# Small-row matmuls of an eight-layer kernel, with weights and moving operands of 128 partitions

### Which function is being tuned?

```python
def _L1_ffn_ref(x, sW1, sb1, sW2, sb2, rW1, rb1, rW2, rb2, gW, gb):
    ...
    weights = jax.nn.softmax(x @ gW + gb, axis=-1)
    topv, topi = jax.lax.top_k(weights, TOP_K)
    gated = (jax.nn.one_hot(topi, E_ROUTER, dtype=weights.dtype) * topv[..., None]).sum(axis=-2)
    router_out = _expert_stack(x, rW1, rb1, rW2, rb2)
    router_enc = jnp.einsum('ebtd,bte->btd', router_out, gated)
    return shared_enc + router_enc + x

def _L2_ffn_ref(x, Wr, Wg, Wu, Wd, Sg, Su, Sd):
    ...
    g = jax.nn.silu(jnp.einsum('th,ehd->etd', xt, Wg))
    u = jnp.einsum('th,ehd->etd', xt, Wu)
    out_all = jnp.einsum('etd,edh->eth', g * u, Wd)
    gathered = out_all[topk_idx, tok, :]
    out = jnp.sum(gathered * topk_w[..., None], axis=1).reshape(B, S, H)
    shared = jax.nn.silu(x @ Sg) * (x @ Su) @ Sd
    return out + shared
```

### What was edited?

The matmuls whose weights and moving operand had 48, 3 or 1 partitions get operands of 128 partitions, and the partitions beyond the used ones hold zeros. `gateT`, the selection `sel`, the similarity's bias row and its ones are cleared by GpSimd before their used rows are written, and semaphores order the clears ahead of the writes. The router's bias and the output bias come from DRAM as 128 rows. GpSimd copies 128 rows of `gateT` to float32 instead of 48. The `zeros` tile has 128 partitions instead of one.

```diff
-        self.zeros = ctx.enter_context(nc.sbuf_tensor("zeros", [1, GW], BF16))
+        self.zeros = ctx.enter_context(nc.sbuf_tensor("zeros", [P, GW], BF16))
...
-        pe.matmul(bank, self.ones_parts[0:self.PARTS, :], self.brow_parts[0][0:self.PARTS, :], start=False,
+        pe.matmul(bank, self.ones_parts, self.brow_parts[0], start=False,
                   stop=True).then_inc(net["p_sim"], 1)
...
             if i == 2:
+                act.wait_ge(net["tables_made"], 3)
                 act.activation(self.ones_parts[rows, :], net.ones[rows, :], ACT.Copy)
...
+        pool.wait_ge(net["out_ready"], ALL_NG)
+        pool.memset(self.bias_words, 0.0).then_inc(net["tables_made"], 1)
         pool.wait_ge(net["p_rest_row"], 3)
...
-                mm = pe.matmul(out, net.ones[0:1, :], b, start=False, stop=True)
+                mm = pe.matmul(out, net.ones, b, start=False, stop=True)
...
-        pe.matmul(bank, self.sel[0:48, e, :], self.gateT[0:48, g * GW:(g + 1) * GW], start=True, stop=True) \
+        pe.matmul(bank, self.sel[:, e, :], self.gateT[:, g * GW:(g + 1) * GW], start=True, stop=True) \
           .then_inc(self.net["gate_wide"], 1)
...
+        if g == 0:
+            act.wait_ge(net["gate_sel"], 3 * self.nth + 2)
         act.wait_ge(net["gate_turned"], self.done(g))
...
     def pool_sel(self, pool):
 
+        net = self.net
+        pool.memset(self.sel_words, 0.0).then_inc(net["gate_sel"], 1)
+        pool.memset(self.gateT_words, 0.0).then_inc(net["gate_sel"], 1)
+        pool.wait_ge(net["gate_sel"], 3 * self.nth + 2)
         pool.tensor_tensor(out=self.sel[0:48, :, :], in0=bc(self.net.pick[0:48, 0:self.experts], 2, P),
...
-            pe.matmul(bank[g % 2], self.b2[0:48, :], self.gateT32[0:48, g * GW:(g + 1) * GW], start=False, stop=True) \
+            pe.matmul(bank[g % 2], self.b2, self.gateT32[:, g * GW:(g + 1) * GW], start=False, stop=True) \
               .then_inc(net["out_ready"], 1)
...
-            pool.tensor_copy(self.gateT32[0:48, w], self.gates.gateT[0:48, w]).then_inc(net["e1_gateT32"], 1)
+            pool.tensor_copy(self.gateT32[:, w], self.gates.gateT[:, w]).then_inc(net["e1_gateT32"], 1)
...
-            pe.matmul(bank[g % 2], net.zeros[0:1, 0:P], net.zeros[0:1, :], start=False, stop=True) \
+            pe.matmul(bank[g % 2], net.zeros[:, 0:P], net.zeros[:, :], start=False, stop=True) \
               .then_inc(net["out_ready"], 1)
...
-    arr["e1_b2"] = np.concatenate([w[e1 + "rb2"], w[e1 + "sb2"]] * 3, axis=0)
-    arr["e1_gw"], arr["e1_gb"] = w[e1 + "gW"], w[e1 + "gb"].reshape(1, E1)
+    arr["e1_b2"] = np.concatenate([w[e1 + "rb2"], w[e1 + "sb2"]] * 3 + [np.zeros((P - 48, P), np.float32)], axis=0)
+    arr["e1_gw"] = w[e1 + "gW"]
+    arr["e1_gb"] = np.concatenate([w[e1 + "gb"].reshape(1, E1), np.zeros((P - 1, E1), np.float32)], axis=0)
```

More of the change, by code:

```diff
@@ L415, in dve, with pool @@
         net.norm_dve_rest(dve, ch, ALL_NG - 1)
-    def pool(self, pool, ch):
+    def pool(self, pool):
         pool.memset(self.net.zeros[:], 0.0).then_inc(self.net["tables_made"], 1)
@@ L490, in __init__ @@
         self.brow = a.take(512)
-        self.brow_sum = a.take(256).bitcast(BF16)
-        self.ones_parts = a.take(P // 2).bitcast(BF16)
+        self.bias_words = a.take(256 + P // 2)
+        self.brow_sum = self.bias_words[:, 0:256].bitcast(BF16)
+        self.ones_parts = self.bias_words[:, 256:].bitcast(BF16)
         self.top = a.take(PC, PTOP)
@@ L1412, in __init__ @@
         self.parts = a.take(NT * 24).bitcast(BF16).rearrange("p (t s e) -> p t s e", t=NT, s=3)
-        self.gateT = turned.take(TOK // 2).bitcast(BF16)
-        self.sel = turned.take(experts * P // 2).bitcast(BF16).rearrange("p (e d) -> p e d", e=experts)
+        self.gateT_words = turned.take(TOK // 2)
+        self.gateT = self.gateT_words.bitcast(BF16)
+        self.sel_words = turned.take(experts * P // 2)
+        self.sel = self.sel_words.bitcast(BF16).rearrange("p (e d) -> p e d", e=experts)
     def done(self, g):
@@ L1559, in pe @@
             if g == 0:
-                self.gates.pe_logits(pe, 0, xT, self.gw[:, 0:E1], self.gb[0:1, 0:E1])
+                self.gates.pe_logits(pe, 0, xT, self.gw[:, 0:E1], self.gb[:, 0:E1])
             for c in range(C1 + self.LAG):
@@ L1593, in pe @@
                     net.group_start(pe, 3, g + 1)
-                    self.gates.pe_logits(pe, g + 1, xT, self.gw[:, 0:E1], self.gb[0:1, 0:E1])
+                    self.gates.pe_logits(pe, g + 1, xT, self.gw[:, 0:E1], self.gb[:, 0:E1])
                 if g + 1 < NG and c == self.TURN:
@@ L1599, in pe @@
                         self.gates.pe_turn(pe, 0)
-                        pe.wait_ge(net["gate_sel"], 1)
+                        pe.wait_ge(net["gate_sel"], 3)
                     pe.wait_ge(net["gate_gateT"], self.gates.done(g))
@@ L2390, in pe @@
                         self.gates.pe_turn(pe, 0)
-                        pe.wait_ge(net["gate_sel"], 2)
+                        pe.wait_ge(net["gate_sel"], 6)
                     pe.wait_ge(net["gate_gateT"], self.gates.done(g))
@@ L2912, in _ @@
             loads3 = [(gelu.w1, "e1_w1"), (gelu.w2, "e1_w2"), (gelu.b1, "e1_b1"),
-                      (gelu.gw[:, 0:E1], "e1_gw"), (gelu.gb[0:1, 0:E1], "e1_gb"), (gelu.b2[0:48, :], "e1_b2")]
+                      (gelu.gw[:, 0:E1], "e1_gw"), (gelu.gb[:, 0:E1], "e1_gb"), (gelu.b2, "e1_b2")]
             loads5 = [(silu.wg, "e2_wg"), (silu.wu, "e2_wu"), (silu.wd, "e2_wd"), (silu.wr[:, 0:E2], "e2_wr")]
@@ L2968, in _ @@
         def _(pool):
-            ch = Chain(pool, net["pool_chain"])
             for layer in layers:
-                layer.pool(pool, ch)
+                layer.pool(pool)
 def constants():
```

### Where does the old version spend its time?

The page is one execution under the profiler, slowest core; times in us unless marked ns, Lnnn a source line. Parts: engine busy times, 40 slices in busy tenths (PEclk is TensorE's granted clock), DMA queues, the critical chain, the costliest instruction groups (busy, mean ns, idle before and its releaser), DMA issues.

```text
span 907.2 us, 11725 instructions; the slowest of 8 cores (898.2 to 907.2 us)
## 1 busy us (share of the span) xinstructions
PE 805.6 (89%) x4055; PEld 415.9 (46%) x4084; DVE 566.4 (62%) x1706; ACT 323.6 (36%) x669; POOL 294.9 (33%) x231
## 2 busy tenths in 40 slices
PE   5879888888979989899999998887899979999876
PEld 2447446666658434344433333344344334444343
DVE  0686699999986764752342365668888443632566
ACT  2243623343330011013343362354455753323223
POOL 0002267777764771841000500301000013434320
PEclk9999999999999999999999999989999998999989
DMA  8300600000000600003000042134022000000200
GB/s 245 67 0 1 203 1 2 1 1 2 1 1 1 199 1 0 1 1 120 1 0 1 4 78 31 27 68 65 2 69 90 1 2 0 0 1 0 74 20 6
DMA packets 16628, 31.56 MB, mean 35 GB/s; under 512 B 4926, under 2 KB 13486, under 8 KB 15150
## 3 DMA queue, kind: packets, MB, share of 16 engines
q1 hardware_dynamic: 15802, 30.72, 13.0%
q0 software_dynamic: 768, 0.10, 0.1%
HBM read 28.91 MB, written 1.70 MB: 34 GB/s over the span
## 4 chain that ended last, share of the span: by engine, by line
PE 59%; DVE 24%; issue 8%; POOL 5%; DMA 2%; ACT 2%; SPq 0%; POOLq 0%; DVEq 0%; ACTq 0%
PE banks L1566 6%; PE banks L1581 5%; DVE work L961 4%; PE banks L2365 4%; DVE late_weights L2206 3%; PE banks L2409 3%; PE banks L2366 3%; PE banks L2002 3%; PE banks L1980 3%; PE banks L1961 3%; PE banks L675 2%; PE banks L661 2%; DVE work L1028 2%; PE banks L1173 2%; PE banks L1209 2%
## 5 line engine op out<-in xcount | busy, mean ns | idle before, releaser
L1054 POOL TENSOR_TENSOR work<-work 128x1024 f32<-128x1024 f32 x62 | 119.4, 1957 | 54.3 <-DVE work L1032 38.9
L2206 DVE TENSOR_REDUCE late_weights<-banks 128x1 f32<-128x512 f32 (+3 forms) x192 | 94.9, 549 | 15.9 <-PE banks L1963 12.4
L2028 ACT ACTIVATE work<-banks 128x1024 f32<-128x1024 f32 (+3 forms) x96 | 73.5, 809 | 58.3 <-PE banks L1982 43.5
L961 DVE SCALAR_TENSOR_TENSOR work<-banks,work 128x1024 f32<-128x1024 f32 x64 | 76.7, 1213 | 15.9 <-PE banks L739 13.7
L1632 ACT ACTIVATE work<-banks,expert_weights 128x512 f32<-128x512 f32 x68 | 46.3, 685 | 93.1 <-PE banks L1566 93.1
L1566 PE MATMUL banks<-xT,expert_weights 128*128 128x512 f32 x136 | 75.1, 637 | 0.7 <-ACT work L1632 0.7
L243 POOL TENSOR_TENSOR rstd<-variance_eps,constants 128x4 f32<-128x4 f32 (+1 forms) x17 | 16.9, 996 | 180.1 <-DVE variance_eps L227 180.1
L2330 POOL DMA_DIRECT2D work<-late_weights x24 | 12.6, 530 | 178.8 <-DVE late_weights L2203 138.4
L675 PE MATMUL banks<-constants,work 128*128 128x128 f32 x512 | 67.6, 275 | 2.6 <-DVE expert_weights L975 2.6
L675 PEld LDWEIGHTS banks<-constants,work 128*128 128x128 f32 x512 | 59.9, 142 | 17.3 <-issue 7.0
L1961 PE MATMUL banks<-work 96*128 96x512 bf16 (+3 forms) x192 | 57.4, 336 | 7.4 <-DVE late_weights L2231 3.2
(11 more groups left out here) (349 smaller groups left out, 1555.9 us busy)
## 6 DMA issues: line engine op xcount, KB each, us to landing
expert_weights<-in_e_w SPq DMA_DIRECT2D x2, 2176.0 KB
late_weights<-in_t_tw SPq DMA_DIRECT2D x1, 2048.0 KB, 9.9
work<-split_q SPq DMA_DIRECT2D x32, 64.0 KB
expert_weights<-in_t_tw SPq DMA_DIRECT2D x1, 2048.0 KB, 8.6
work<-split_k SPq DMA_DIRECT2D x8, 192.0 KB
expert_weights<-in_e_wg SPq DMA_DIRECT2D x1, 1152.0 KB, 7.2
expert_weights<-in_e_wu SPq DMA_DIRECT2D x1, 1152.0 KB, 12.2
expert_weights<-in_e_wd SPq DMA_DIRECT2D x1, 1152.0 KB, 12.7
```

Of the source, the lines that this page charges most:

```text
L961: dve.scalar_tensor_tensor(out=weights, in0=net.pairs[(2, 0)[h % 2]][:, :], scalar=8.0, in1=weights, op0=ALU.is_gt, op1=ALU.mult).then_inc ...
L1054: return engine.tensor_tensor(out=e, in0=bc(fx[:, h, :], 2, PKEYS), in1=bc(ed[:, PH + h, :], 1, PKEYS), op=ALU.mult)
L2028: act.activation(self.e[:, n % 2, 2 * pair:2 * pair + 2, lo:GW], net.pairs[2 + pair][:, :].rearrange("p (q t) -> p q t", q=2)[:, :, lo:GW] ...
L2206: dve.reduce_max(self.m[:, r, 2 * it + half, h:h + 1], bank[:, 0:width], AX.X).then_inc(net["f_unit_read"], 1)
```

### How fast was the old version?

| what | value |
|---|---|
| time, median of 3 runs | 910.62 us (909.47 to 911.92) |
| span of the profiled execution, slowest core (core 2) | 907.2 us |
| spans of the 8 cores | 898.2 to 907.2 us |
| TensorE busy (matmul) | 805.6 us, 89% |
| TensorE weight loads | 415.9 us, 46% |
| VectorE / ScalarE / GpSimd busy | 566.4 / 323.6 / 294.9 us |
| chain that ended last | TensorE 59%, VectorE 24%, issue 8%, GpSimd 5% |

### What was expected?

TensorE was taken to set the time in the two expert layers; savings of 17.5 us less 3.5 us for waits and clock gave 14 us saved, so 896.5 us, between 892 and 904.

### What happened to the run time?

New time over old: 0.9824, so faster.

| | before | after |
|---|---|---|
| time, median | 910.62 us | 895.38 us |
| ratio to before, 95% interval | | 0.9824 (0.9809 to 0.9839) |
| span of the profiled execution | 907.2 us | 893.6 us |
| TensorE matmuls busy | 805.6 us, 89% | 795.3 us, 89% |
| weight loads busy | 415.9 us | 422.9 us |

The kernel became 15.2 us faster, 1.8%; the span of the profiled execution fell by 13.6 us. TensorE's busy share did not move. The two busy times of the matmuls are not quite alike: the profile before has 4055 matmul records beside 4084 weight loads, the profile after 4084 of both, so some records of before are missing.

What follows compares the result with a forecast made beforehand.

Steps and rivals of the forecast that it cites:

- The loss for each spread: Expert layers: about 0.31 us lost at each 48-row spread between two f32 pairs, about 0.1 us at each weight load.
- The loss comes from the differing number of rows: Weight loads around the spreads: exposed because row counts differ, not the type; 128 rows should hide them.
- 46 x 0.31 = 14.3 us for the spreads: Both expert layers: 30 + 16 gate spreads, each saving 0.31 us, together 14.3 us.
- The router biases at 16 x 0.1 us: Expert layers: 16 router biases filled to 128 rows save about 0.1 us each, 1.6 us.
- the output biases at 1.2 us: Expert layers: four output biases filled to 128 rows save 1.2 us.
- the zero matmuls: Two closing zero matmuls: filled to 128 rows, they save 0.4 us.
- 3.5 us taken off for waits and clock: Expert layers: a denser TensorE may wait more for operands and get a lower clock; 3.5 us deducted.
- The other side: Loads stay exposed, nothing gained; clock falls from 0.98 to 0.94 over some 270 us, ending near 921 us; slower 0.03.
- The GpSimd clears: Before the first spread: added clears cost GpSimd 2 to 3 us, but its selection ends at 420.1 us, spread at 427.5.
- the product-key layer's similarity biases: Eight similarity biases, up to 2.5 us, lie where TensorE waits for VectorE; nothing counted.

### Why the prediction came out right, and which of its terms did not

The forecast was 896.5 us (892 to 904) and the kernel took 895.38 us, from 910.62. **The main cause of the measured gain is that the 46 gate spreads (the matmuls that repeat an expert's gate over 128 partitions) no longer interrupt the run of 128-row matmuls: with 48 rows each cost 0.30 us at weight loads that no matmul covered.** With 64 rows in the spreads and the rest of the change kept the kernel took 904.1 us, with 65 rows 894.36 us: 9.7 us from this alone.

**The loss for each spread, right.** The prediction took 0.31 us from the pace of the matmuls around a spread. From the f32 matmul ahead of it to the second one behind it the kernel before shows 2.24 us and the changed kernel 1.94 us, so 0.30 us went. The spread stayed bf16 between f32 matmuls, so the loss was not one of the type, as the prediction had it. The Trainium skill, "TensorEngine Tiling (Array Packing)", section "Key Properties", says that changing the tiling mode drains TensorE. The trace agrees with that rule if a matmul of up to 64 rows counts as another mode, which the kernel never asks for and no run here shows by itself: with every 48-row spread issued twice, the second starts 0.22 us after the first, with its load covered, and only the steps from 128 to 48 rows and back are uncovered.

**"The loss comes from the differing number of rows", too wide.** 65 rows beside 128 cost nothing, 64 cost as much as 48 (2.23 us from pair to pair). The kernel before already held evidence against it: its 96-row matmuls in the forgetting attention follow 128-row ones without loss, as in these rows of weight loads, then of matmuls (the start comes first, then the length):

```profile
640.28 0.10 PEld L1982 LDWEIGHTS banks<-constants 128*128 128x128 bf16 x1
640.39 0.10 PEld L1961 LDWEIGHTS banks<-work 96*128 96x128 bf16 x1
640.44 0.10 PEld L1963 LDWEIGHTS banks<-constants 128*128 128x128 bf16 x1
...
640.39 0.22 PE L1982 MATMUL banks<-constants 128*128 128x128 bf16 x1
640.44 0.38 PE L1961 MATMUL banks<-work 96*128 96x512 bf16 x1
640.66 0.22 PE L1963 MATMUL banks<-constants 128*128 128x128 bf16 x1
```

The 96-row matmul starts 0.05 us behind one of 128 columns, and the next 0.22 us behind its own 512 columns: nothing is added on either side.

The same page of the Trainium skill, "TensorEngine Tiling (Array Packing)", section "Available Configurations", lists row tiles of 128, 64 and 32 rows; the step between 64 and 65 agrees with it. The filling up to 128 rows is thus more than is needed here, and costs nothing that shows: 65 and 128 rows have the same pace, 1.94 us.

**46 x 0.31 = 14.3 us for the spreads, too large as a share of the time.** With the 0.30 us measured it is 46 x 0.30 = 13.8 us. The spreads alone brought 10.7 us, and the step from 64 to 65 rows 9.7 us. In the SiLU stretch that holds 12 spreads nothing was lost: 85.9 us with 64 rows, 82.3 us with 65, 0.30 us for each. In the GELU layer the same step gave 161.2 to 153.45 us, 7.75 us for 30 spreads, 0.26 us for each. Two things took from the rest. Part became waiting (the GELU layer takes its tokens in two groups): in the second GELU group of the changed kernel TensorE idles for 6.8 us where it idled for 5.9 us before. And a lower clock takes from single cores: with only the spreads changed, the first GELU group ran at a granted clock of 0.95 to 0.98 on seven cores and took 0.8 to 2.5 us longer there than on the eighth, at 1.00. The rest of the gap between stages and whole time is not settled.

**The router biases at 16 x 0.1 us and the output biases at 1.2 us, counted wrongly.** An f32 matmul leaves two records in the profile, so the groups marked "x16" and "x4" are 8 router biases and two output biases. A router bias disturbed its own load and the next one: a bias and the router matmul behind it, each 0.32 us from start to start before, are 0.22 us each after, 0.2 us for each bias, and the two slips cancelled to 1.6 us, by luck. From the first router matmul to the first output bias, where the spreads had 128 rows in both, it took 70.5 us with one-row router biases and 68.9 us with 128-row ones (on two chips, at clock 1.00): 1.6 us. The output biases gave 0.4 and 0.2 us, 0.6 us instead of 1.2. With the spreads at 48 rows and the rest of the change kept the kernel took 903.9 us against 907.48, 3.6 us less, with an interval of 0.2 to 10.5 us; the sum of these terms and the zero matmuls (0.3 and 0.1 us) is 2.6 us.

**3.5 us taken off for waits and clock, too much.** The corrected terms make 13.8 + 1.6 + 0.6 + 0.4 = 16.4 us, and 15.2 us came, so only 1.2 us had to come off; that the terms ahead of it were 1.1 us too large made up for a part, by luck. The waits took 0.9 us in the second GELU group. The clock did not fall in the GELU layer but rose: the first group's gain of 6.8 us is 4.3 us from its 15 spreads (73.3 us with 64 rows, 69.0 us with 65, both at clock 1.00), 1.6 us from the router biases, and the 0.9 us left goes with the clock, 0.98 before on seven cores and 1.00 after. Whether the change raised it is not shown: it differed from core to core in the run with only the spreads changed. The way to the GELU layer was 1.85 us longer in the profiled execution (407.2 to 409.05 us); its granted clock between 0 and 100 us was 0.97 to 0.99 where it was mostly 1.00 before. In the runs with 64 and 65 rows this way was 406.95 and 406.5 us with the same code, so it is not laid to the change.

**The other side, not met.** The prediction feared uncovered loads throughout and a clock of 0.94 in the expert layers. The loads are covered, and in both GELU groups the granted clock was 1.00 after. The GpSimd clears took 0.90 and 0.53 us where 2 to 3 us had been allowed; the selection behind them ends 4.6 us before the first spread, so they cost nothing there.

### What carries over to other kernels?

Where TensorE sets the pace with 128-row matmuls, look at the starts of the matmuls around each one with few rows, not at its busy time: here starts that came 0.1 us late, at the small matmul and at the two records behind it, were the sign of uncovered weight loads. Filling the operands with zero rows, here past 64, took the gaps away for the price of a clear. Grouping the small matmuls together should pay the change once; this rests on the run with each spread issued twice, and a grouped kernel was not tried. Where another engine is waited for, as at the product-key layer's similarity biases, the same filling brought nothing that shows: the way to the GELU layer took 406.7 us with three rows and 406.3 to 407.0 us with 128, in three runs.

### What did the runs show that had not been expected?

- The boundary is sharp: 64 rows 2.23 us and 65 rows 1.94 us from pair to pair, 904.1 against 894.36 us in time.
- The loss comes in three steps for each spread between f32 matmuls: its own start, the start of the f32 matmul behind it, and that matmul's second record each come 0.1 us later than at the pace of 128-row matmuls. A second small matmul behind the first adds none (0.22 us from start to start).
- In the same stage of the same code the granted clock differed from core to core: with the spreads alone changed, the first GELU group took 70.5 us at clock 1.00 and 73.0 us at 0.95 to 0.96. That is up to 2.5 us on a core, beside 10.7 us for the whole gain of that run.
- The Trainium skill, "TensorE: Matmul & The Clock Gate", section "The mechanism", states that a weight load overlaps with matmuls in flight only where the row groups (the strips of 32 rows that an instruction uses) differ. Here loads for 128 rows, and for 65 rows, start 0.42 us ahead of their matmuls while matmuls on the same rows run, and a load for 64 rows does not. The measurement decides.
